# First layer's experts add weighted rows to the residual by an accumulating scatter

### What does this kernel compute?

```python
x = L0_attn_x                       # (4, 2048, 256) float32, 8,192 tokens
xn = _layernorm(x, axis=-1)
x = x + _L0_attn_ref(xn, ...) + _L0_ffn_ref(xn, ...)     # 8 experts, top 2, 256 -> 1024 -> 256
xn = _layernorm(x, axis=-1)
x = x + _L1_attn_ref(xn, ...) + _L1_ffn_ref(xn, ...)     # two Mamba scans; 32 experts, top 1
...
# _L0_ffn_ref, for each of the 4 sequences (capacity 1.2 * 2 * 2048 / 8 rows per expert):
top_k_logits, expert_indices = jax.lax.top_k(logits, K)
expert_probs = jax.nn.softmax(top_k_logits, axis=-1)
pos = jnp.cumsum(one_hot, axis=0) * one_hot - 1
expert_inputs = buf.at[ei.ravel(), pos.ravel()].add(xr)
h = jnp.einsum('eti,eih->eth', einp2, w_c_fc) + b_c_fc
g = jnp.einsum('eti,eih->eth', einp2, w_gate) + b_gate
o = jnp.einsum('eth,eho->eto', jax.nn.silu(h * g), w_c_proj) + b_c_proj
sel = eo[i, p]                      # a token past the capacity reads the last row of its expert
return jnp.sum(pr[..., None] * sel, axis=1)
```

### What was edited?

Routing writes four more numbers behind each row of the experts' buffer (1,040 bytes a row in place of 1,024): the difference of the two weights, the second weight, the first expert's number and the token's number. In the first experts VectorE works out from them each row's weight and its row in `res0`, ScalarE scales the finished rows, and GpSimd sends them by indirect DMA with addition straight into `res0`; slots with no token go to spare rows behind it. `out0` is gone. The last row of each expert and sequence is kept in `last`, and the joining stage adds it, for tokens past the capacity, by one small product per tile (`miss` holds the weights); its gathers and weighted additions are gone. One operand of the routing, the zeroed area and the staging of the first weights are laid out anew to match.
Two further changes: in the second experts rows are loaded a turn earlier and the order of the functions differs on VectorE, ScalarE and TensorE; in both mixers the skip products of odd tiles are issued ahead of the transposes of tokens.

```diff
+                if sent is not None:
+                    done(v.tensor_copy(sent[:, :, FIRST_E], which_f[:, :, 0]))
+                    done(v.tensor_scalar(sent[:, :, NUMBER], own[:, 0, :], 1.0 - trash, None, ALU.add))
...
+                    done(v.tensor_tensor(sent[:, :, W_DIFF], picks[0].weight[:], picks[1].weight[:], ALU.subtract))
+                    done(v.tensor_copy(sent[:, :, W_SECOND], picks[1].weight[:]))
...
+                    for k in range(2):
+                        done(v.tensor_tensor(overs[k][:], overs[k][:], picks[k].weight[:], ALU.mult))
+                    settle()
+                    for k, to in enumerate((place, miss)):
+                        done(v.tensor_tensor(to[:], chosen[k][:], bc(overs[k][:].unsqueeze(2), [P, NT, experts]), ALU.mult))
+                    settle()
+                    done(v.tensor_tensor(miss[:], miss[:], place[:], ALU.add))
...
-def experts_l0(nc, env, buf, out_buf, w_fc, w_gate, w_proj, bias_cols, bias_rows):
+def experts_l0(nc, env, buf, res0, last, w_fc, w_gate, w_proj, bias_cols, bias_rows):
...
-                def free(it):
-                    sp.wait_ge(out_stored[it.s], it.q * 16 + 16)
-                    sp.sem_inc(freed.sem, 1)
-                def store(it):
-                    row = at_row(sp, it, GR)
-                    sp.wait_ge(added.sem, added.at(it.g))
-                    Carrier.carry(sp)
-                    sp.dma_start(out_buf[bass.ds(row, GR), :].rearrange("(p t) d -> p t d", t=SUB), out[it.s][0:GP]).then_inc(out_stored[it.s], 16)
+                def store_last(it):
+                    e, u, j = expert(sp, it)
+                    if j:
+                        place = j * CAP0 - 1 - j * GR
+                        row = e + (j - 1) * E0
+                        sp.wait_ge(added.sem, added.at(it.g))
+                        Carrier.carry(sp)
+                        sp.dma_start(last[bass.ds(row if isinstance(row, int) else sp.snap(row), 1), :],
+                                     out[it.s][place // SUB:place // SUB + 1, place % SUB, :]).then_inc(last_stored, 16)
+                def free_out(it):
+                    e, u, j = expert(sp, it)
+                    if j:
+                        sp.wait_ge(last_stored, it.turn * 128 + (u * 64 + j * 16))
+                    sp.sem_inc(out_free.sem, 1)
+                def arrive(it):
+                    sp.wait_ge(sent[it.s], it.q * (16 * SUB) + 16 * SUB)
...
-                pipelined(sp, 5, ITEMS, UN, (0, load_x), (2, store), (3, free), (1, next_weights))
+                for stage in (out_free, arrived):
+                    stage.open(sp)
+                pipelined(sp, 5, ITEMS, UN, (0, load_x), (2, store_last), (2, free_out), (1, next_weights), (3, arrive))
...
+                def know(it):
+                    e, u, j = expert(dve, it)
+                    held = it.lane % HELD
+                    dve.wait_ge(x_loaded[it.s], it.q * 16 + 16)
+                    dve.wait_ge(known.sem, known.at(it.g - 1))
+                    col = lambda c: x_in[it.s][0:GP, :, c]
+                    v.scalar_tensor_tensor(out=mine[0:GP], in0=col(FIRST_E), scalar=expert_no[0:GP, bass.ds(e, 1)], in1=col(W_DIFF),
+                                           op0=ALU.is_equal, op1=ALU.mult).then_inc(known.sem, 1)
+                    v.scalar_tensor_tensor(out=others[0:GP], in0=col(NUMBER), scalar=0.0, in1=spare[0:GP], op0=ALU.is_equal, op1=ALU.mult).then_inc(known.sem, 1)
+                    dve.wait_ge(known.sem, known.at(it.g, 2))
+                    dve.wait_ge(arrived.sem, arrived.at(it.g - HELD))
+                    v.tensor_tensor(weight_of[0:GP, held, :], mine[0:GP], col(W_SECOND), ALU.add).then_inc(known.sem, 1)
+                    v.scalar_tensor_tensor(out=number[0:GP], in0=col(NUMBER), scalar=-1.0, in1=others[0:GP], op0=ALU.add, op1=ALU.add).then_inc(known.sem, 1)
+                    dve.wait_ge(known.sem, known.at(it.g, 4))
+                    v.tensor_copy(to_row[0:GP, held, :], number[0:GP]).then_inc(known.sem, 1)
...
-                            dve.wait_ge(freed.sem, freed.at(it.g - 2))
+                            dve.wait_ge(out_free.sem, out_free.at(it.g - 2))
+                            dve.wait_ge(scaled.sem, scaled.at(it.g - 2))
...
-                pipelined(dve, 5, ITEMS, UN, (2, add_bias), (1, hidden), (0, low_x), (1, next_weights))
+                pipelined(dve, 5, ITEMS, UN, (2, add_bias), (1, hidden), (0, low_x), (0, know), (1, next_weights))
...
+                def send(it):
+                    pool.wait_ge(scaled.sem, scaled.at(it.g))
+                    Carrier.carry(pool)
+                    pool.wait_ge(arrived.sem, arrived.at(it.g - 1))
+                    Carrier.carry(pool)
+                    for t in range(SUB):
+                        pool.indirect_dma_start(res0[:, :], bass.IndirectOffsetOnAxis(ap=to_row[0:GP, it.lane % HELD, t:t + 1], axis=0),
+                                                scaled_out[it.s][0:GP, t, :], None, compute_op=ALU.add).then_inc(sent[it.s], 16)
...
-                pipelined(pool, 5, ITEMS, UN, (1, hidden), (1, next_weights))
+                pipelined(pool, 5, ITEMS, UN, (3, send), (1, hidden), (1, next_weights))
...
+                def scale(it):
+                    act.wait_ge(added.sem, added.at(it.g))
+                    act.wait_ge(arrived.sem, arrived.at(it.g - 2))
+                    held = it.lane % HELD
+                    for t in range(SUB):
+                        i = a.activation(scaled_out[it.s][0:GP, t, :], out[it.s][0:GP, t, :], ACT.Copy, scale=weight_of[0:GP, held, t:t + 1])
+                    i.then_inc(scaled.sem, 1)
...
-                pipelined(act, 5, ITEMS, UN, (1, set_bias), (1, hidden), (0, high_x))
+                pipelined(act, 5, ITEMS, UN, (1, set_bias), (1, hidden), (0, high_x), (2, scale))
...
-                def gather(it):
-                    pool.wait_ge(summed.sem, summed.at(it.g - SL))
-                    Carrier.carry(pool)
-                    for n, t in enumerate(tiles(it)):
-                        for k in range(2):
-                            pool.indirect_dma_start(got[k][it.b][:, n, :], None, out0[:, :],
-                                                    bass.IndirectOffsetOnAxis(ap=picks[k].read[:, t:t + 1], axis=0)).then_inc(gathered[it.b], 16)
...
-                unrolled(DEPTH, ITEMS, (0, gather), (2, root_of))
+                unrolled(DEPTH, ITEMS, (2, root_of))
...
-                def add_first(it):
+                def add_missed(it):
                     dve.wait_ge(loaded[it.b], it.grp * 16 + 16)
-                    dve.wait_ge(gathered[it.b], (it.grp + 1) * 16 * 2 * G)
-                    dve.wait_ge(summed.sem, summed.at(it.g - SL))
-                    for n, t in enumerate(tiles(it)):
-                        i = v.scalar_tensor_tensor(out=part[it.b][:, n, :], in0=got[0][it.b][:, n, :], scalar=picks[0].weight[:, t:t + 1],
-                                                   in1=res_in[it.b][:, n, :], op0=ALU.mult, op1=ALU.add)
-                    i.then_inc(first.sem, 1)
-                def add_second(it):
-                    dve.wait_ge(first.sem, first.at(it.g))
+                    dve.wait_ge(made_up.sem, made_up.at(it.g))
                     dve.wait_ge(centred.sem, centred.at(it.g - SL))
-                    for n, t in enumerate(tiles(it)):
-                        i = v.scalar_tensor_tensor(out=x1[it.b][:, n, :], in0=got[1][it.b][:, n, :], scalar=picks[1].weight[:, t:t + 1],
-                                                   in1=part[it.b][:, n, :], op0=ALU.mult, op1=ALU.add)
-                    i.then_inc(summed.sem, 1)
+                    v.tensor_tensor(x1[it.b][:], pX[:], res_in[it.b][:], ALU.add).then_inc(summed.sem, 1)
...
-                unrolled(DEPTH, ITEMS, (3, centre), (2, add_first), (4, low_part), (2, add_second), (2, measure), (5, keep), (6, find_best), (7, find_which))
+                unrolled(DEPTH, ITEMS, (3, centre), (2, add_missed), (4, low_part), (2, measure), (5, keep), (6, find_best), (7, find_which))
...
+                def tell(it):
+                    act.wait_ge(laid.sem, laid.at(it.g))
+                    act.wait_ge(made_up.sem, made_up.at(it.g - 2))
+                    nc.scalar.activation(missed[it.s][:], pM[0:E0], ACT.Copy).then_inc(told.sem, 1)
...
+                def lay(it):
+                    pe.wait_ge(told.sem, told.at(it.g - 1))
+                    for n, t in enumerate(tiles(it)):
+                        i = t_.transpose(pM[0:E0, n, :], miss[:, t, :], env.ident[:])
+                    i.then_inc(laid.sem, 1)
+                def make_up(it):
+                    pe.wait_ge(told.sem, told.at(it.g))
+                    pe.wait_ge(summed.sem, summed.at(it.g - 1))
+                    for n, t in enumerate(tiles(it)):
+                        i = t_.matmul(pX[:, n, :], missed[it.s][:, n, :], last_in[:, t * P // SEQ, :], start=True, stop=True)
```

(117 more changed lines are left out.)

31 lines of the change are left out of this document (21 added, 10 removed).

### What did one profiled run look like?

How to read it: one execution, slowest core, us unless ns; L and a number is a source line. 1 busy time by engine, 2 the same in 40 slices (tenths; PEclk the granted TensorE clock), 3 DMA queues, 4 the chain that set the end, 5 groups by cost and what they waited for, 6 DMA issues and landing times. The chain is left out here.

```text
span 4150.7 us, 66710 instructions
## 1 busy us (share of the span) xinstructions
PE 3636.8 (88%) x20880; PEld 3011.3 (73%) x20880; DVE 2395.7 (58%) x4749; ACT 1742.8 (42%) x3045; POOL 1926.1 (46%) x1595
## 2 busy tenths in 40 slices
PE   7699969999999999995637999999888679999998
PEld 7467658888888888984525777777677557777776
DVE  6488833333333333334875777777533367777776
ACT  2477623333333333331015655655433245555553
POOL 2588623334333343325823455454355434545443
PEclk9899989999999999996558999999999889999998
DMA  8133221111111111104831111111155411111211
GB/s 293 47 102 105 91 79 50 53 49 54 50 44 60 42 50 50 40 25 125 270 118 56 56 56 51 56 54 50 42 156 166 127 53 55 53 54 52 58 50 32
DMA packets 201059, 319.31 MB, mean 77 GB/s; under 512 B 21808, under 2 KB 143408, under 8 KB 200704
## 3 DMA queue, kind: packets, MB, share of 16 engines
q1 hardware_dynamic: 180800, 262.95, 19.9%
q0 software_dynamic: 18432, 50.36, 3.9%
q10 hardware_dynamic: 1600, 3.15, 0.2%
HBM read 179.59 MB, written 136.77 MB: 76 GB/s over the span
## 5 line engine op out<-in xcount | busy, mean ns | idle before, releaser
L1107 POOL TENSOR_TENSOR m_ht_lo<-m_act,m_ht_hi 128x492 fp32r<-128x492 f32 x320 | 399.9, 1250 | 859.7 <-DVE m_ht_hi L1057 859.7
L1143 ACT ACTIVATE m_gate<-m_pG,m_gate_bias 128x492 f32<-128x492 f32 x320 | 215.1, 672 | 906.3 <-PE m_pG L1192 886.7
L1063 DVE SCALAR_TENSOR_TENSOR m_prod<-m_pH,m_cols,m_gate 128x492 f32<-128x492 f32 x320 | 233.5, 730 | 576.0 <-ACT m_gate L1143 450.3
L1209 PE MATMUL m_pO<-m_w_hi,m_ht_hi 128*123 128x256 f32 x1280 | 362.0, 283 | 1.6 <-issue 1.3
L1209 PE MATMUL m_pO<-m_w_hi,m_ht_lo 128*123 128x256 f32 x1280 | 359.2, 281 | 0.0
L1209 PE MATMUL m_pO<-m_w_lo,m_ht_hi 128*123 128x256 f32 x1280 | 358.7, 280 | 0.0
L1894 POOL TENSOR_TENSOR mb_seg_hi<-mb_da_hi,mb_upto 128x1024 fp32r<-128x1024 f32 x64 | 120.8, 1888 | 411.0 <-DVE mb_yz L2000 367.0
L1894 POOL TENSOR_TENSOR mf_seg_hi<-mf_da_hi,mf_upto 128x1024 fp32r<-128x1024 f32 x64 | 120.8, 1888 | 401.9 <-DVE mf_yz L2000 360.7
L1192 PE MATMUL m_pH<-m_xt_hi,m_w_hi 128*128 128x492 f32 x640 | 246.2, 385 | 10.9 <-issue 10.9
L1192 PE MATMUL m_pH<-m_xt_lo,m_w_hi 128*128 128x492 f32 x640 | 247.8, 387 | 0.0
L1192 PE MATMUL m_pG<-m_xt_lo,m_w_hi 128*128 128x492 f32 x640 | 247.4, 387 | 0.0
(11 more groups left out here) (456 smaller groups left out, 10788.3 us busy)
## 6 DMA issues: line engine op xcount, KB each, us to landing
m_raw<-in_w_experts SPq DMA_DIRECT2D x32, 768.0 KB, 5.0
dram_buf<-zeros SPq DMA_DIRECT2D x41, 480.0 KB, 6.3
m_x_in<-dram_buf SPq DMA_DIRECT2D x40, 492.0 KB
dram_out<-m_out SPq DMA_DIRECT2D x40, 492.0 KB
dram_xt<-c_xt SPq DMA_DIRECT2D x32, 512.0 KB, 4.9
mf_xt<-dram_xt SPq DMA_DIRECT2D x64, 256.0 KB, 2.7
mb_xt<-dram_xt SPq DMA_DIRECT2D x64, 256.0 KB, 2.7
dram_buf<-zeros SPq DMA_DIRECT2D x32, 320.0 KB, 3.6
```

Of the source, the lines that this page charges most:

```text
L1063: v.scalar_tensor_tensor(out=prod[hc % 2][:], in0=pH[hc % 2][:], scalar=cols[:, 0, bass.ds(e, 1), hc:hc + 1].rearrange("p o c -> p (o c)") ...
L1107: p.tensor_tensor(ht[1][:, hc, :], act_f[hc % 2][:], ht[0][:, hc, :].bitcast(F32), ALU.subtract).then_inc(h_low.sem, 1)
L1143: a.activation(gate[hc % 2][:], pG[hc % 2][:], ACT.Identity, bias=gate_bias[u][:, hc:hc + 1]).then_inc(gated.sem, 1)
L1209: last = t_.matmul(pO[half][0:GP, t, :], ht[a][:, hc, sub * GP:(sub + 1) * GP], pj(b, u, hc), start=(t == 0 and hc == 0 and n == 0), stop= ...
```

### How fast was the old version?

| | us |
|---|---|
| time, median of 3 runs | 4156.92 |
| lowest and highest run | 4147.85, 4164.17 |
| profiled execution: time | 4152.7 |
| profiled execution: span | 4150.7 |
| PE busy in the span | 3636.8 (88%) |
| DVE busy | 2395.7 (58%) |
| ACT busy | 1742.8 (42%) |
| POOL busy | 1926.1 (46%) |

### What was predicted before the run?

The prediction took TensorE to bound the first experts and, unless the clock rises, the joining stage. Joining stage -45, second experts -30, mixers -10, loop end +6, routing and wider rows +5: -74 us, 4,083 us, range 4,030 to 4,135.

### What happened to the run time?

About level: a run takes 0.49% less time than it did.

| | median us | ratio to the kernel before, 95% interval |
|---|---|---|
| before | 4155.37 | |
| changed | 4135.36 | 0.9951, 0.9937 to 0.9965 |

A forecast was written before the change was run, and what follows sets the result against it.

The forecast's parts named there:

- TensorE's work in the joining stage: Joining stage: two transposes and two matmuls add about 2 us to 3.6; 4.1 us an item taken, 45 us saved.
- What was taken off: Joining stage: gathers go, 1,536 to 1,024 KB an item; VectorE loses four 0.47 us operations, gains one of about 0.7.
- Expert loop: First layer's experts: TensorE busy 1,248.65 of 1,250 us, added VectorE, ScalarE and GpSimd work fits, no loss in the loop.
- The strongest way to the other side: First experts' scatters chain at 43 us an item, loop 200 us longer, about 4,280 us; chance of slower by over 0.5%: 0.07.
- End of the expert loop: After the first experts' last addition, scaling, issue and landing follow: 6 us more.
- Routing and wider rows: Routing and the experts' wider buffer rows: 5 us more.
- Second experts: Second layer's experts: new order takes up TensorE's waits of 17.2 and 8.0 us in 140; 30 us saved of at most 50.
- Mixers: Both mixers: odd tiles' skip products fill the transposes' wait for VectorE, 4.9 us in nine tiles; 10 us saved.

### Why was the prediction wrong?

The main cause of the small gain is the joining stage, which was forecast to fall from 176 to about 131 us and rose from 195.5 to 250.0 us. Its gathers (and with them a third of its bytes) went away, but each of its 32 items now has two small float32 products and two transposes more on TensorE, at half the granted clock. With these made for the first item alone the kernel took 4,018 us and an item 3.97 us, where the changed kernel took 4,135 us and 7.75 us. Of these 3.8 us an item 2.1 are TensorE's added work; 1.7 come from the place of the products in TensorE's order, where they closed a loop through VectorE and GpSimd.

Point by point:

- **TensorE's work in the joining stage: the step that failed.** The prediction put about 2 us on top of the 3.6 us that TensorE worked on an item, said that this bounds the stage unless the clock rises, and then took 4.1 us an item, which holds only if it does. It gave no reason for a rise, and there was none: the granted clock was 0.50 in the whole stage, and still 0.50 when another order kept TensorE busy for 50.00 of 50 us. At that clock the work alone is 6.06 us an item, no less than the 5.97 us with the gathers. By its own sum of 5.6 us it should have forecast a stage about as long as before. The 3.6 us were too low as well: they rest on 5.5 us an item, and an item took 5.97 us before, with 4.0 us on TensorE (33.46 of 50 us). 4.0 and the added 2 come close to the 6.06 us that were measured.
- **The loop was not followed.** The sum compared engines' work and left out who waits for whom. The product came behind the transposes in TensorE's order, and addition, statistics, root and centring had to follow before the next transposes. This cost another 1.7 us an item: with the product moved to the front of TensorE's turn the kernel took 4,085 us, and TensorE was busy for 50.00 of 50 us. The wait that the profile shows, 1.44 us for VectorE's low part, was not what held it; with VectorE's two steps exchanged only 0.45 us an item came back (4,117 us).
- **What was taken off did come off.** Of 50 us DMA fell from 86% to 39%, VectorE from 41 to 24 and GpSimd from 40 to 4 us; part of that is the slower pace, but by item too VectorE's work fell from 4.9 to 3.7 us and the traffic from 1.6 to 1.0 MB. Without the products the stage ran at 264 GB/s, so the freed resources were real, but TensorE's new bound lay where the old one had been. Forecast were 45 us less, measured 54.5 us more.
- **Expert loop: right.** It was forecast not to move; it took 2.6 us more in 1,318.5, with TensorE busy 1,248.32 of 1,250 us. GpSimd's busy time rose by 356 us in these 1,250, more than forecast, as an accumulating issue takes 2.41 us and not about 1, and none of it held TensorE up. The strongest way to the other side was a chain of scatters slower than an item, put at 38 us. An item in fact passes every 33.8 us (1,318.5 us for 39), and its four scatters take at most 19 us from the first issue to the last landing (1922.48 to 1941.43 us at the loop's end), so the chain had room.
- **End of the expert loop: mis-sized.** 6 us were forecast, 16.3 measured. The last item waits 7.80 us for the one before to land, issues four times at 2.4 us and lands; the forecast left that wait out. With the addition taken out of the scatter 13.8 of these 16.3 us were gone. The Trainium skill, Collectives: The Full Stack, Part 3 ("The bandwidth ceiling"), says of the reducing step of a collective, which adds in the DMA path, that it is slower because the add needs "two source reads". The longer landing here (7.9 us against 4.6) fits that, but no run shows which reads are made.
- **Routing and wider rows: right.** 5 us were forecast, 5.2 measured up to the first bias addition of the first experts.
- **Second experts: right in kind, half in size.** 30 us were forecast of at most 50, 59.3 measured. TensorE is now busy 140.00 of 140 us where it had been busy 114.81. An expert's time fell from 8.60 to 6.68 us. With only the waits gone it would have fallen to 7.05 us (114.8 / 140 of 8.60); but the recorded busy time of one expert's products shrank too once nothing had to wait. So the cap of 50 us was itself too low, and the forecast took only part of it.
- **Mixers: right in kind, far too small.** 10 us were forecast, 36.2 measured. TensorE's wait ahead of the transposes fell from 10.7 to 1.1 us in 300 us. The forecast had read 4.9 us of this wait in nine tiles; that comes to 70 us over the two mixers' 128 tiles, of which it took a seventh and the change gave half. Part of the rest came back as another wait: other products of TensorE (`mb_seg_hi` with `mb_past_r`) now wait 6.4 us in 300 for ScalarE, where they had waited 1.3.

The two reorderings alone, with gathers and dense store kept, gave 4,057 us, a ratio of 0.9761 to the kernel before, against 0.9951 with the scatter added: the scatter costs 79 us and eats up four fifths of what they bring.

### What carries over to other kernels?

Where work moves from DMA to TensorE in a stage that runs at half the granted clock, price it at half the clock, and take the sum as it stands: a busy TensorE need not bring the clock back (here 50.00 of 50 us busy, and the clock at 0.50). Behind that sum, walk once round the loop of one item in the new program order, across all engines; the wait that the profile names may be a symptom, as here, and the cure is to issue first what the longest chain begins with. Measure bundled changes apart before judging them: here a loss of 79 us lay hidden behind a gain of 99.

### What did the runs show of the hardware?

- TensorE stayed at 0.50 of its clock (1.2 GHz) while it was recorded busy for 50.00 of 50 us, twice in a row, with 48-column products, an 8-row product and transposes. In the second experts it was at 1.00 with 140.00 of 140 us busy. So the busy time in the records alone did not tell here which level is granted, and why the clock stayed low in the joining stage is open. The Trainium skill, TensorE: Matmul & The Clock Gate, Part 1, says that activity releases the throttle; read as recorded busy time, this trace disagrees (50.00 of 50 us at 0.50).
- A float32 product of 8 rows by 256 columns is recorded in two passes, at 670 ns each on average at this clock; two such products held TensorE for 2.07 us an item, for a correction that only tokens past the capacity need.
- An indirect DMA with addition of 123 rows of 1,024 bytes cost 2.41 us of issue and 7.9 us to land (medians); the same without addition 1.40 and 4.6 us. In packets the two differ by 76,800, which is 480 for each of the 160 issues.
